# Taking masks, first norm and key diagonal from PSUM, and the first norm's inverse deviation as a power on GpSimd

## What was changed

The squared scores stay in PSUM, and the masks read them there; the first norm and the key diagonal also take one operand from PSUM. TensorE therefore waits for the masks before it writes those banks again. Both masks now stand before the residual on VectorE, and the norm before the routes. The constant feature of the keys is written by ScalarE from the sum over the keys, ahead of its copies of the values. GpSimd forms the inverse deviation with an addition and a power, in place of ScalarE's root and VectorE's reciprocal, and the table loads for the root in the attention part are gone.

```diff
 # TensorE
                 def query_features(n):
-                        pe.wait_ge(k2_ready, n)
+                        pe.wait_ge(kd_ready, n)
                 def keys(n):
-                    pe.wait_ge(sq_ready, 2 * n + 1)
+                    pe.wait_ge(at_ready, 2 * n + 1)
                 def values(n, u):
-                        pe.wait_ge(sq_ready, 2 * n + 2)
+                        pe.wait_ge(at_ready, 2 * n + 2)
                 def attend(k, d):
-                            pe.wait_ge(res_ready, k)
+                            pe.wait_ge(x1_ready, k)
                 def grow_state(k, b):
                         pe.wait_ge(kd_ready, k + 1)
+                        pe.wait_ge(kc_ready, k + 1)
                 def grow_delta(k):
-                    pe.wait_ge(sq_ready, 2 * (k + 1) + 2)
+                    pe.wait_ge(at_ready, 2 * (k + 1) + 2)
 # ScalarE
                 def score_squares(n, p):
-                    nc.scalar.activation(at[:, 8 * p:8 * p + 8, :],
-                                         abcd[:, 2 * p:2 * p + 2, :].rearrange("p g (j n) -> p (g j) n", j=4),
-                                         ACT.Square, bias=one_col, scale=0.25).then_inc(sq_ready, 1)
+                    pair = abcd[:, 2 * p:2 * p + 2, :]
+                    nc.scalar.activation(pair, pair, ACT.Square, bias=one_col, scale=0.25).then_inc(sq_ready, 1)
-                def deviation(k):
-                    act.wait_ge(var_ready, k + 1)
-                    nc.scalar.activation(sd[:], mv[:, 1:2], ACT.Sqrt, bias=eps_col).then_inc(sd_ready, 1)
+                def key_constant(n):
+                    act.wait_ge(ks_ready, n + 1)
+                    if n:
+                        act.wait_ge(dl_done, n)
+                    nc.scalar.activation(kf[:, :, DK], ksum[:], ACT.Identity, bias=three_col, scale=-1.0).then_inc(kc_ready, 1)
                 def chunk(k):
-                    deviation(k)
+                    if n < LAST:
+                        key_constant(n)
                     take_values(n, 0)
                     take_values(n, 1)
-                load_table(ACT.Sqrt)
+                load_table(ACT.Exp)
 ...
                     if k == LAST - 1:
                         routing_exp(0)
-                        load_table(ACT.Sqrt)
 # VectorE
                 def mask_scores(n, p):
-                    nc.vector.scalar_tensor_tensor(out=at[:, heads, :], in0=at[:, heads, :], scalar=1.0,
+                    nc.vector.scalar_tensor_tensor(out=at[:, heads, :],
+                                                   in0=abcd[:, 2 * p:2 * p + 2, :].rearrange("p g (j n) -> p (g j) n", j=4), scalar=1.0,
                                                    in1=mask.unsqueeze(1).broadcast_to([P, 8, P]),
                 def key_diagonal(n):
+                    kb = A[:, 0:NH * DK].rearrange("p (h i) -> p h i", i=DK)
-                    step(nc.vector.reduce_sum(ksum[:], k2[:, :, 0:NA], AX_X))
-                    step(nc.vector.scalar_tensor_tensor(out=kdiag[:], in0=k2[:, :, NA:2 * NA], scalar=2.0,
-                                                        in1=ksum[:].unsqueeze(2).broadcast_to([P, NH, NA]),
+                    nc.vector.reduce_sum(ksum[:], k2[:, :, 0:NA], AX_X).then_inc(ks_ready, 1)
+                    step(nc.vector.scalar_tensor_tensor(out=kdiag[:], in0=kb, scalar=2.0,
+                                                        in1=ksum[:].unsqueeze(2).broadcast_to([P, NH, DK]),
                                                         op0=ALU.mult, op1=ALU.subtract))
-                    nc.vector.tensor_tensor(kf[:, :, 0:NA], kdiag[:], k2[:, :, 0:NA], ALU.mult).then_inc(kd_ready, 1)
+                    nc.vector.tensor_tensor(kf[:, :, 0:DK], kdiag[:], kb, ALU.mult).then_inc(kd_ready, 1)
                 def add_residual(k):
-                    nc.vector.tensor_tensor(res[:], FB[:, 0:D], x_all[:, k], ALU.add).then_inc(res_ready, 1)
-                    step(nc.vector.bn_stats(stats[:], res[:]))
+                    step(nc.vector.tensor_tensor(FB[:, 0:D], FB[:, 0:D], x_all[:, k], ALU.add))
+                    step(nc.vector.bn_stats(stats[:], FB[:, 0:D]))
                 def norm(k):
-                    step(nc.vector.reciprocal(rs[:], sd[:]))
-                    nc.vector.scalar_tensor_tensor(out=x1_all[:, k], in0=res[:], scalar=mv[:, 0:1], in1=rs[:].broadcast_to([P, D]),
-                                                   op0=ALU.subtract, op1=ALU.mult).then_inc(x1_ready, 1)
+                    nc.vector.tensor_scalar(x1_all[:, k], FB[:, 0:D], mv[:, 0:1], rs[:], ALU.subtract, ALU.mult).then_inc(x1_ready, 1)
                 def chunk(k):
                     mask_scores(n, 0)
+                    mask_scores(n, 1)
                     add_residual(k)
                     if n < LAST:
                         take_keys(n)
-                    mask_scores(n, 1)
+                    norm(k)
                     if k:
                         take_routes(k - 1)
-                    norm(k)
                     add_delta(k)
 # GpSimd
+                def deviation(k):
+                    pool.wait_ge(var_ready, k + 1)
+                    step(nc.gpsimd.tensor_tensor(ve[:], mv[:, 1:2], eps_col, ALU.add))
+                    nc.gpsimd.tensor_tensor(rs[:], ve[:], power_col, ALU.pow).then_inc(rs_ready, 1)
                     take_x(k + 1)
+                    deviation(k)
                     if k + 1 < LAST:
                         key_products(k + 1)
```

More of the change, by code:

```diff
@@ L58, in shape_constants @@
                     bias[d * NA + i] = 1.0
-    c = np.zeros((P, C_COL + 8), np.float32)
+    c = np.zeros((P, C_COL + 10), np.float32)
     c[:, 0:P] = np.eye(P)
@@ L68, in shape_constants @@
         c[32 * g:32 * g + 32, C_COL + 6 + g % 2] = 1.0
+    c[:, C_COL + 8] = 3.0
+    c[:, C_COL + 9] = -0.5
     c[:, C_COL] = bias[0:P]
@@ L97, in block_kernel @@
         wo_sb = sb("wo_sb", [P, NH * DV // P, D])
-        cst = sb("cst", [P, C_COL + 8])
+        cst = sb("cst", [P, C_COL + 10])
         ident, mask = cst[:, 0:P], cst[:, P:2 * P]
@@ L103, in block_kernel @@
         block = [cst[:, C_COL + 6 + e:C_COL + 7 + e] for e in range(2)]
+        three_col = cst[:, C_COL + 8:C_COL + 9]
+        power_col = cst[:, C_COL + 9:C_COL + 10]
         pw_sb = sb("pw_sb", [64, D])
@@ L127, in block_kernel @@
         ksum = sb("ksum", [P, NH])
-        kdiag = sb("kdiag", [P, NH, NA])
+        kdiag = sb("kdiag", [P, NH, DK])
         kf = sb("kf", [P, NH, KFW])
@@ L135, in block_kernel @@
         yT = sb("yT", [P, NH * DV // P, P])
-        res = sb("res", [P, D])
         stats = sb("stats", [P, 6])
@@ L139, in block_kernel @@
         table_probe = sb("table_probe", [P, 1])
-        sd = sb("sd", [P, 1])
+        ve = sb("ve", [P, 1])
         rs = sb("rs", [P, 1])
@@ L166, in block_kernel @@
         qf_ready, qx_ready, sq_ready, v_ready = sem("qf_ready"), sem("qx_ready"), sem("sq_ready"), sem("v_ready")
-        st_ready, yt_ready, sd_ready, x1t_ready = sem("st_ready"), sem("yt_ready"), sem("sd_ready"), sem("x1t_ready")
+        st_ready, yt_ready, rs_ready, x1t_ready = sem("st_ready"), sem("yt_ready"), sem("rs_ready"), sem("x1t_ready")
         at_ready, k2_ready, kd_ready, kp_ready = sem("at_ready"), sem("k2_ready"), sem("kd_ready"), sem("kp_ready")
-        yn_ready, res_ready, var_ready, x1_ready = sem("yn_ready"), sem("res_ready"), sem("var_ready"), sem("x1_ready")
+        yn_ready, var_ready, x1_ready = sem("yn_ready"), sem("var_ready"), sem("x1_ready")
         dl_ready, z_ready, x_parts_ready, rw_ready = sem("dl_ready"), sem("z_ready"), sem("x_parts_ready"), sem("rw_ready")
+        ks_ready, kc_ready = sem("ksum_ready"), sem("key_const_ready")
         zsaved, wkv_ready, dve_step = sem("z_saved"), sem("wkv_parts_ready"), sem("dve_step")
@@ L423, in chunk @@
                     if k == 0:
-                        pe.wait_ge(k2_ready, 2)
+                        pe.wait_ge(kd_ready, 2)
                         project_unit(5, A)
@@ L611, in _ @@
                 act.wait_ge(init_g, N_INIT_G)
+                key_constant(0)
                 take_values(0, 0)
@@ L674, in _ @@
                 take_turned_x1(LAST - 1)
-                deviation(LAST)
                 hidden_products(0)
@@ L745, in key_diagonal @@
                 def key_diagonal(n):
+                    kb = A[:, 0:NH * DK].rearrange("p (h i) -> p h i", i=DK)
                     dve.wait_ge(k2_ready, n + 1)
-                    step(nc.vector.reduce_sum(ksum[:], k2[:, :, 0:NA], AX_X))
-                    step(nc.vector.scalar_tensor_tensor(out=kdiag[:], in0=k2[:, :, NA:2 * NA], scalar=2.0,
-                                                        in1=ksum[:].unsqueeze(2).broadcast_to([P, NH, NA]),
+                    if n:
+                        dve.wait_ge(kc_ready, n)
+                    nc.vector.reduce_sum(ksum[:], k2[:, :, 0:NA], AX_X).then_inc(ks_ready, 1)
+                    dve.wait_ge(ks_ready, n + 1)
```

(26 more changed lines are left out.)

## The computation

```python
# per head, q and k have 16 features, v has 64
f(x) = [1, x / 2, vec(x x^T) / (sqrt(2) * 4)]
A = tril(f(q) @ f(k)^T)          # equals ((q.k/4 + 1)^2 + 1) / 2 under the diagonal
y = (A @ v) / (f(q) . cumsum(f(k)) + 1e-12)
x1 = layernorm(x + y @ Wo)       # (r - mean) / sqrt(var + 1e-5)
```

## Where the time went without the edit

| what | value |
|---|---|
| time, median of 3 runs (lowest to highest) | 435.26 us (434.05 to 435.47) |
| the profiled execution: its own time, and its span | 434.14 us, 432.4 us |
| busy: PE, DVE, ACT, POOL | 368.2, 281.9, 219.0, 168.9 us |
| chain that ended last: PE, DVE, ACT | 45%, 37%, 11% of the span |
| granted TensorE clock from 40 to 285 us | 1.00 of full speed |
| first masks of two chunks in a row start at | 152.20 and 171.46 us; later 266.55 and 285.51 us |
| DVE in the chunk from 152.20 us: residual and statistics; key copies; sums added to the state; sum over keys | 0.75; 0.65; 1.0; 0.45 us, start to start |
| DVE in the chain of the first chunk: kdiag at L749 and kf at L752 | 2.18 and 2.34 us |

### One profiled run, no edit

One profiled execution on the slowest core, in us unless ns is written; L12 is line 12 of the kernel. 1 busy time (PEld: TensorE's weight loads), 2 busy tenths in 40 slices (PEclk: granted clock), 3 DMA queues, 4 the chain that ended last, 5 costly groups with the idle time before them and its releaser, 6 DMA issues.

```text
span 432.4 us, 13129 instructions
## 1 busy us (share of the span) xinstructions
PE 368.2 (85%) x5519; PEld 280.3 (65%) x5519; DVE 281.9 (65%) x860; ACT 219.0 (51%) x467; POOL 168.9 (39%) x213
## 2 busy tenths in 40 slices
PE   5589998898989898898989889895877899999963
PEld 2367777676777677677767768673665666666642
DVE  3365573937566483847648384765176899999995
ACT  1636545454635445453544634361625766666662
POOL 2051352707134360704325050532001677777751
PEclk9769999999999999999999999999699899999986
DMA  8500000001000000000000000000000000000003
GB/s 271 154 2 2 3 4 2 3 2 61 16 4 2 3 2 3 2 4 2 3 2 4 2 3 2 3 2 2 2 3 1 0 2 2 0 2 2 0 2 97
DMA packets 5074, 7.27 MB, mean 17 GB/s; under 512 B 460, under 2 KB 3736, under 8 KB 5016
## 3 DMA queue, kind: packets, MB, share of 16 engines
q1 hardware_dynamic: 5016, 6.43, 4.8%
HBM read 5.38 MB, written 1.05 MB: 15 GB/s over the span
## 4 chain that ended last, share of the span: by engine, by line
PE 45%; DVE 37%; ACT 11%; issue 4%; DMA 1%; POOL 0%; SPq 0%; DVEq 0%; ACTq 0%
DVE at L732 8%; DVE x_all L779 6%; PE abcd L275 5%; PE abcd L281 5%; PE s L346 4%; PE ef L321 4%; ACT at L543 4%; PE ef L324 4%; PE abcd L283 4%; PE abcd L282 4%; DVE kdiag L749 4%; DVE yn L725 3%; DVE sx L761 3%; ACT qx L538 2%; PE ef L333 2%
## 5 line engine op out<-in xcount | busy, mean ns | idle before, releaser
L966 POOL TENSOR_TENSOR kf<-k 128x1088 f32<-128x1088 f32 x30 | 74.2, 2494 | 185.6 <-PE abcd L361 132.7
L732 DVE SCALAR_TENSOR_TENSOR at<-at,cst 128x1024 f32<-128x1024 f32 x32 | 38.9, 1220 | 75.0 <-ACT at L543 75.0
L321 PE MATMUL ef<-st,qf 128*64 128x66 f32 x960 | 59.1, 224 | 16.3 <-DVE yn L725 15.1
L321 PEld LDWEIGHTS ef<-st,qf 128*64 128x64 f32 x960 | 51.8, 137 | 24.7 <-DVE yn L725 17.1
L324 PE MATMUL ef<-v,at 128*64 128x66 f32 x1024 | 62.0, 228 | 0.0
L531 ACT ACTIVATE qf<-abcd,cst 128x1024 f32<-128x1024 f32 x32 | 33.9, 1110 | 50.0 <-PE abcd L253 50.0
L324 PEld LDWEIGHTS ef<-v,at 128*64 128x64 f32 x1024 | 55.5, 143 | 0.1
L543 ACT ACTIVATE at<-abcd,cst 128x1024 f32<-128x1024 f32 x32 | 33.9, 1111 | 14.0 <-PE abcd L275 14.0
L623 ACT ACTIVATE prod<-abcd,mix_all 128x128 f32<-128x128 f32 x128 | 35.9, 358 | 9.6 <-PE abcd L283 8.7
L346 PEld LDWEIGHTS s<-v,kf 128*64 128x64 f32 x840 | 28.3, 142 | 17.8 <-DVE kf L752 14.4
L723 DVE TENSOR_SCALAR den<-ef 128x8 f32<-128x8 f32 x32 | 5.2, 161 | 46.2 <-PE ef L333 42.5
(11 more groups left out here) (132 smaller groups left out, 814.5 us busy)
## 6 DMA issues: line engine op xcount, KB each, us to landing
out<-x_all SPq DMA_DIRECT2D x4, 256.0 KB, 2.3
xT_all<-xT SPq DMA_DIRECT2D x1, 768.0 KB, 6.9
w_raw<-w1T SPq DMA_DIRECT2D x1, 768.0 KB, 4.4
w_raw<-w2T SPq DMA_DIRECT2D x1, 768.0 KB, 4.4
w_raw<-wkv SPq DMA_DIRECT2D x1, 640.0 KB, 5.2
wo_sb<-wo SPq DMA_DIRECT2D x1, 512.0 KB, 8.2
wqk_sb<-wqk SPq DMA_DIRECT2D x1, 256.0 KB, 2.8
xT_all<-xT SPq DMA_DIRECT2D x1, 256.0 KB, 3.9
```

The source lines that it names most:

```text
L321: nc.tensor.matmul(ef[half, p, c:c + VW], qf[k % 2][:, h, half], st[:, h, :], start=first, stop=False, skip_group_check=True)
L732: nc.vector.scalar_tensor_tensor(out=at[:, heads, :], in0=at[:, heads, :], scalar=1.0, in1=mask.unsqueeze(1).broadcast_to([P, 8, P]), op0= ...
L966: nc.gpsimd.tensor_tensor(out4, here, ahead, ALU.mult).then_inc(kp_ready, 1)
```

## Timing with the edit

Slower: a run takes 1.1% more time than it did.

The changed kernel takes 438.64 us (median of 4 runs, 437.49 to 440.64). The kernel before took 434.65 us over its runs beside it. The ratio is 1.0114, with a 95% interval of 1.0068 to 1.016: slower by about 1.1% (the two medians alone are 0.9% apart). The profiled execution took 437.49 us, with a span of 435.7 us, where the one of before had 432.4 us.

The account below looks back on a forecast made before the run. The prediction took each chunk to be bound by the path from first mask through key sum, constant and value copies to attention: about +12 us over 14 chunks, less about 2 and 1.28 us, about +9 us; 443.5 us, range 433 to 452.

Parts of the forecast that it names:

- The mechanism in a chunk: Attention chunks: VectorE's waits beside GpSimd go, but ScalarE's value copies now stand behind `key_constant`; 0.65 to 0.95 us lost per chunk.
- the sign of the whole: Whole kernel: slower by over 0.3%, chance 0.73; within 0.3%, 0.07; faster by over 0.3%, 0.20.
- The main cause: ScalarE in each chunk: value copies stand behind `key_constant`, which waits for the key sum; attention starts 7.0 us after first mask.
- The reading: VectorE beside GpSimd's key products: one PSUM operand ends the wait, some 1.7 us for the norm, about 0.7 us for `kdiag`.
- the loss in a chunk: Attention's second half starts at 11.9 us instead of 11.25 or 10.95: 0.65 to 0.95 us in 14 chunks, about +12 us.
- The sum: Whole kernel: about +12 us in the chunks, less what is given back, makes about +9 us, 444 us.
- The list of terms up to the start of the attention: From first mask: masks 2.3, statistics 0.75, power 1.1, norm 0.4, state sums 1.0, key sum 0.45, constant 0.3, copy 0.65: 7.0 us.
- the time from there to the second half: TensorE, from attention's start to its second half, with query features and state growth between: about 4.9 us.
- The power on GpSimd: In each chunk, between statistics and norm: the power beside the key copies takes about 1.1 us.
- What was given back: First chunk's `kdiag` and `kf`, about 2 us, and one table load on the path, 1.28 us with its probe.
- The strongest way to the other side: Power and constant hide, copies by 6.2 us, TensorE runs gapless: chunks gain 0.3 us, about 428 us; faster has chance 0.20.

## Looking back

### Why the prediction was right or wrong

The prediction was slower, 443.5 us with a range of 433 to 452 us. The kernel took 438.64 us, 1.1% more than before. The mechanism in a chunk was right; its size was not, and the sign of the whole was partly luck, as the balance below shows.

**The main cause was seen and is shown.** In the change ScalarE writes the constant feature of the keys, which needs VectorE's sum over the keys, ahead of its copies of the values, which need no more than TensorE's product. The attention of the next chunk needs the values. So it starts 6.86 us after the first mask of the chunk, where it started after 4.99 us, and what VectorE saves is used up. With the constant moved behind the copies and nothing else changed, the chunk fell from 19.40 to 18.18 us and the kernel from 438.64 to 424.45 us. The chunks of before took 19.26 and 18.96 us: the loss in the usual chunks is smaller than what this one wait costs, 1.22 us.

**The gain was real, and larger than the change shows.** The reading was that VectorE's norm (2.04 us beside GpSimd's key products, 0.35 us without them) waits for the GpSimd instruction, and that an operand from PSUM ends this. With norm and key diagonal taken from PSUM in the kernel before, and the constant behind the value copies, the kernel took 410.75 us, 5.3% less, and ten of its twelve usual chunks 17.54 us. Against that the changed kernel is slow by 1.86 us in such a chunk, in two parts: 0.64 us (18.18 - 17.54) remain when the constant is moved, and 1.22 us (19.40 - 18.18) were the constant. The 0.64 us fit TensorE's waits for the masks, which the change needs because the squared scores stay in PSUM: its value products start 3.92 us after the first mask (156.38 us in the profile after) where they started 3.25 us after it (155.45 us), which is 0.67 us. The first line is of before, the second of after:

```profile
155.45 0.48 PE L281 MATMUL abcd<-wkv_hi,x_hi 128*128 128x512 f32 x1
```

```profile
156.38 0.48 PE L285 MATMUL abcd<-wkv_hi,x_hi 128*128 128x512 f32 x1
```

That part is read from the traces; no run gave only the masks or only the old order back.

The Trainium skill, "SBUF — State Buffer", section "Who interferes with whom", says that a VectorE instruction contends with a GpSimd instruction that reads SBUF if two of its own inputs are in SBUF, and with GpSimd if it is a `tensor_scalar` or a copy in a mode that takes two ports, where who issues first has the shared ports for the whole instruction, and that `tensor_reduce` never contends on Trainium2. The traces agree on each of these that they show. `kf`, with two inputs in SBUF, took 2.35 us beside a product in place of 0.44 us. The norm as a `tensor_scalar` on SBUF, in the changed kernel with the residual kept there, took 2.24 us when it began 0.07 us behind the product and 0.35 us when it began 0.22 us ahead of it. The sum over the keys, a `tensor_reduce`, took 0.42 us beside the product in every kernel.

**The step that was mis-sized is the loss in a chunk.** The sum put the second half of the attention 11.9 us after the first mask, and so 0.65 to 0.95 us more in each of 14 chunks, about 12 us (14 times the middle of the two is 11.2 us). The trace shows 11.47 us. The list of terms up to the start of the attention gave 7.0 us and was 6.86 us; the time from there to the second half was taken as 4.9 us and is 4.61 us, since the matrix products of one step start before those of the step before have ended: the three groups last 2.74, 1.14 and 1.04 us, 4.92 us in all, and adding them up counts the overlap twice. The twelve usual chunks lost 0.14 to 0.45 us each, 3.5 us together.

**The power on GpSimd** was given 1.1 us beside the key copies. Addition and power took 0.83 us in a usual chunk (155.65 to 156.47 us), of which 0.28 us stood out behind the copies. That is within the term: the norm began 0.94 us behind the statistics.

**Three things were not in the sum.** The second chunk grew by 2.37 us, where 0.9 us were forecast for any chunk: one projection writes the bank in which the keys now stay, and TensorE waited 1.44 us for the key diagonal before it. With norm and key diagonal from PSUM in the kernel before, the second chunk took 20.21 us too, so this goes with the keys in PSUM. Behind the last first mask 2.50 us were lost, where nothing was forecast: 1.46 us because GpSimd forms the low parts of the experts' first inputs after the last power (with the two put the other way round, that wait was gone), and about 0.9 us because in the last chunk the first norm's inverse deviation is no longer hidden: the norm waits 0.93 us for the power and starts 4.05 us after the first mask where it started 3.29 us after it, the second mask having moved ahead of the statistics, and the second half of the attention, which waits for VectorE there, starts 9.85 us after the mask where it was 8.93 us. This second part is read from the traces and was not tried alone.

**What was given back** was put at 3.3 us and was 5.1 us, 0.47 us of it ahead of the first mask of all. The first chunk gained 2.64 us (about 2 forecast), its `kdiag` and `kf` falling from 2.17 and 2.34 us to 0.42 us each. The chunk with the exponential gained 1.95 us. From the start of VectorE's subtraction for it to ScalarE's query squares it was 2.62 us and is 1.10 us, the table load and its probe being gone; another 0.9 us lie between those squares and the next mask, where the granted clock was 0.62 before and 0.79 after over the 8 us ahead of the mask, and that is not the change's work as far as these traces tell.

**The balance, and the luck in it.** The usual chunks lost 3.5 us, the second chunk 2.4 us and the end 2.5 us; 5.1 us came back; the span grew by 3.3 us. What was forecast by its mechanism, the usual chunks against what was given back, comes to 3.5 - 5.1 = -1.6 us, and to about -0.7 us without the 0.9 us of the clock: by itself no slowdown. The kernel came out slower because of the second chunk and the end, which were not foreseen, and the overstated loss in the chunks made room for them within the range.

The strongest way to the other side was that the constant is short enough to hide, with the value copies 6.2 us or less after the mask. They came after 6.14 us, so the condition on the copies was met, but not what it was said to bring: TensorE did not run without a gap, it waited 1.31 to 1.58 us for the copy in each usual chunk, and the attention started 0.72 us behind the copy's start. With the constant behind the copies it started 5.64 us after the mask, and the kernel was faster indeed, 424.45 us.

### What to carry to other kernels

Before an engine's queue is given a small instruction, ask what it waits for and who stands behind it: 0.32 us of work in front of the value copies cost 14 us, since its input came last in the chunk, and behind the copies it cost nothing. When an instruction of VectorE takes several times longer beside GpSimd than without it, move an operand to PSUM for every such instruction beside it: the norm alone gave 4.2 us, since the key features behind it were held instead, and norm and key diagonal together, with the constant written by ScalarE behind its copies, gave 22.7 us. Test the parts of a bundled change alone: here those parts were worth 5.3%, and the rest of the bundle, the constant's place in the queue above all, took more than that back.

### What the runs showed of the hardware

The order of start decided whether the norm waited: on SBUF it took 2.24 us when it began 0.07 us behind a GpSimd product, and 0.35 us when it began 0.22 us ahead of one. Between two products of GpSimd VectorE slipped in: with the norm alone from PSUM, `kdiag` took 0.44 us there, the pair of products took 5.04 us where it takes 4.42 us undisturbed, and `kf`, started 0.48 us later, took 2.35 us.

A power of one column on GpSimd took 0.55 us and an addition 0.19 us. ScalarE's squares took 1.08 us for 128x1024 with output to PSUM and 1.11 us to SBUF.
